# Where a group's extra TensorE products stand in a fused attention and expert kernel: end of the first step or end of the second

## The edit

Inside a stream (0 <= n < last) the first product of each pair moves from the list behind `kt` 0 to the list behind `kt` 1, where it stands behind `rows`. These are `z`, `a`, `n`, `qs`, `ks`, and `k` of a feed-forward sequence. The second of each pair stays behind `kt` 2. Before and behind a stream's groups nothing moves. ScalarE's evacuations of these products follow the list too, so they come behind the exponentials of `kt` 1, and the order in which the ring of score banks is handed out changes with it.

```diff
--- before.py
+++ after.py
@@ -369,23 +369,28 @@
         for qt in range(QT):
             self.put([("max", n, qt, j) for j in range(J)])
 
+    def early_place(self, n):
+
+        return 1 if 0 <= n < self.last else 0
+
     def slot(self, n, kt):
 
         names = []
+        first = kt == self.early_place(n)
         r = n % G
-        if kt == 0 and self.ranked(n) is not None:
+        if first and self.ranked(n) is not None:
             names += [("rank", self.ranked(n))]
         if self.attended(n) is not None:
-            names += [("a" if kt == 0 else "proj", self.attended(n))]
+            names += [("a" if first else "proj", self.attended(n))]
         if self.renormed(n) is not None:
-            names += [("n" if kt == 0 else "gate", self.renormed(n))]
+            names += [("n" if first else "gate", self.renormed(n))]
         if r == 0 and self.has((n + 8) // G):
-            names += [("z" if kt == 0 else "q", (n + 8) // G)]
+            names += [("z" if first else "q", (n + 8) // G)]
         if r == 1 and self.has((n + 7) // G) and not self.ffn((n + 7) // G):
-            names += [("qs" if kt == 0 else "k", (n + 7) // G)]
+            names += [("qs" if first else "k", (n + 7) // G)]
         if r == 2 and self.has((n + 6) // G):
             b = (n + 6) // G
-            names += [("v" if kt else "k" if self.ffn(b) else "ks", b)]
+            names += [("v" if not first else "k" if self.ffn(b) else "ks", b)]
         return names
 
     def group(self, n, kt):
@@ -394,7 +399,7 @@
             names += [("rows", n + 1)]
         if kt == 2 and 2 <= n <= self.last and n % 2 == 0:
             names += [("out", n - 1)]
-        if kt in (0, 2):
+        if kt in (self.early_place(n), 2):
             names += self.slot(n, kt)
         self.groups[n, kt] = names
         if 0 <= n < self.last:
```

## What the kernel has to compute

```
def _layernorm(x, axis=-1, eps=1e-05): ...

def _msa(x, w_qkv, w_proj):            # 16 heads of 8
    attn = softmax(einsum('bhnd,bhmd->bhnm', q, k) / sqrt(8))
    return (attn @ v) @ w_proj

def _moe_mlp(x, gate_w, gate_b, w1, w2):
    logits = xf @ gate_w + gate_b
    one_hot = one_hot(argmax(logits), 8)
    h = gelu(einsum('td,edh->teh', xf, w1))
    return einsum('te,ted->td', one_hot, einsum('teh,ehd->ted', h, w2))

def ffn(x):
    x = x + _msa(_layernorm(x) * ln1_w + ln1_b, w_qkv, w_proj)
    return x + _moe_mlp(_layernorm(x) * ln2_w + ln2_b, gate_w, gate_b, w1, w2)

x = x + 0.5 * ffn(_layernorm(x))
x = x + attention(_layernorm(x))       # rotary embedding, 4 key/value heads
x = x + 0.5 * ffn(_layernorm(x))
```

## Baseline

| | |
|---|---|
| time before, median of 3 | 1447.89 us (1445.42 to 1450.14) |
| the profiled execution: its time, its span | 1446.69 us, 1445.0 us |
| TensorE (PE) busy | 1319.0 us, 91% |
| VectorE (DVE) busy | 1160.8 us, 80% |
| ScalarE (ACT) busy | 1089.6 us, 75% |
| GpSimd (POOL) busy | 761.1 us, 53% |
| granted TensorE clock, mean | 0.974 |
| chain that ended last | PE 46%, DVE 24%, ACT 12%, issue 9%, POOL 4% |

### Its profile

How to read it: one execution, slowest core, us unless ns; L and a number is a source line. 1 busy time by engine, 2 the same in 40 slices (tenths; PEclk the granted TensorE clock), 3 DMA queues, 4 the chain that set the end, 5 groups by cost and what they waited for, 6 DMA issues and landing times.

```text
span 1445.0 us, 35424 instructions
## 1 busy us (share of the span) xinstructions
PE 1319.0 (91%) x12132; PEld 555.2 (38%) x12132; DVE 1160.8 (80%) x1906; ACT 1089.6 (75%) x2316; POOL 761.1 (53%) x1141
## 2 busy tenths in 40 slices
PE   3799999999989887999999989999999999998995
PEld 1123333333239872223333223323333333334895
DVE  6899999999945357988988879999998999994541
ACT  2588888888875563888888868888888888877563
POOL 5535466652237684755575465345455755324753
PEclk9799999999999996999999999999999999999998
DMA  2433322221112313321221122222222222111233
GB/s 82 130 107 97 90 81 74 81 83 47 31 37 73 108 54 115 97 56 48 68 68 57 46 64 72 69 57 57 58 68 59 64 63 74 43 26 43 82 114 114
DMA packets 102079, 103.21 MB, mean 71 GB/s; under 512 B 31600, under 2 KB 73648, under 8 KB 101904
## 3 DMA queue, kind: packets, MB, share of 16 engines
q1 hardware_dynamic: 74080, 60.55, 15.2%
q0 software_dynamic: 21216, 36.63, 8.8%
q10 hardware_dynamic: 6608, 3.79, 0.9%
HBM read 54.81 MB, written 44.01 MB: 68 GB/s over the span
## 4 chain that ended last, share of the span: by engine, by line
PE 46%; DVE 24%; ACT 12%; issue 9%; POOL 4%; DMA 2%; SPq 1%; DVEq 0%; ACTq 0%; POOLq 0%
DVE maxima L1307 19%; PE banks L925 12%; PE banks L912 9%; ACT work L1278 8%; PE banks L891 7%; PE banks L1668 4%; PE banks L1677 4%; PE banks L953 3%; PE banks L979 2%; ACT outT L1118 1%; PE banks L995 1%; DVE stats L1387 1%; POOL sorted_x L735 1%; POOL by_token L1651 1%; DMA by_token<-work 1%
## 5 line engine op out<-in xcount | busy, mean ns | idle before, releaser
L1307 DVE TENSOR_REDUCE maxima<-banks 128x2 f32<-128x1024 f32 x768 | 914.3, 1217 | 118.2 <-PE banks L891 109.2
L1278 ACT ACTIVATE work<-banks 128x512 f32<-128x512 f32 x1536 | 805.5, 602 | 58.5 <-PE banks L912 47.3
L912 PE MATMUL banks<-Q,K 51*128 51x512 bf16 x1536 | 508.5, 387 | 34.4 <-ACT work L1278 21.6
L891 PE MATMUL banks<-K,Q 48*128 48x512 bf16 x1536 | 495.1, 394 | 23.3 <-DVE maxima L1307 14.5
L925 PE MATMUL banks<-work,V 128*18 128x256 f32 x6144 | 482.8, 387 | 6.1 <-ACT outT L1118 2.5
L912 PEld LDWEIGHTS banks<-Q,K 51*128 51x128 bf16 x1536 | 115.3, 93 | 298.4 <-ACT work L1278 115.4
L925 PEld LDWEIGHTS banks<-work,V 128*18 128x18 f32 x6144 | 103.6, 96 | 261.9 <-issue 205.8
L891 PEld LDWEIGHTS banks<-K,Q 48*128 48x128 bf16 x1536 | 105.7, 94 | 152.4 <-issue 71.5
L586 POOL TENSOR_TENSOR full<-full,hi 128x512 f32<-128x512 f32 x40 | 46.2, 1156 | 178.8 <-ACT hi L1139 100.1
L1651 POOL DMA_INDIRECT by_token<-work x76 | 76.5, 1007 | 44.7 <-ACT work L1711 33.7
L1677 PE MATMUL banks<-w,work 128*128 x736 | 99.1, 278 | 0.6 <-ACT work L1711 0.6
(11 more groups left out here) (200 smaller groups left out, 1396.1 us busy)
## 6 DMA issues: line engine op xcount, KB each, us to landing
Q<-q_scratch SPq DMA_DIRECT2D x188, 96.0 KB, 2.2
q_scratch<-hi POOLq DMA_DIRECT2D x100, 128.0 KB, 3.2
K<-k_scratch SPq DMA_DIRECT2D x188, 48.0 KB
K<-k_scratch SPq DMA_DIRECT2D x188, 32.0 KB
k_scratch<-hi POOLq DMA_DIRECT2D x40, 128.0 KB
work<-sorted_x SPq DMA_DIRECT2D x76, 66.0 KB
w<-in_w SPq DMA_DIRECT2D x16, 256.0 KB
N<-by_token SPq DMA_DIRECT2D x14, 256.0 KB, 4.0
```

The source lines that it names most:

```text
L891: fill(nc.tensor.matmul(bank, q4[rows, n % SLOTS, j // 2, qt * P:(qt + 1) * P], k4[rows, n % SLOTS, j // 2, :], start=True, stop=True), "m ...
L912: nc.tensor.matmul(scp[place % EXPS][:, :], k4[rows, n % SLOTS, j // 2, kt * P:(kt + 1) * P], q4[rows, n % SLOTS, j // 2, :], start=True, ...
L1278: nc.scalar.activation(prob[:, kt, j ^ 1, :], scp[plan.scores[x] % EXPS][:, :], ACT.Exp, scale=SCALE).then_inc(s.probs, 1)
L1307: nc.vector.tensor_reduce(c.maxima[:, at:at + 9:8], c.banks[:, k * S:(k + 2) * S].rearrange("p (m n) -> p m n", m=2), AX.X, ALU.max).then_ ...
```

## Timing with the edit

Change in run time: +0.79%.

The changed kernel takes 1458.55 us (median of 5, 1457.91 to 1460.85) against 1447.89 us: a ratio of 1.0079, 95% interval 1.0064 to 1.0095, so 10.7 us slower.

The account below looks back on a forecast made before the run. TensorE was taken to bind the streams most (725 of 760 us busy), with VectorE and ScalarE near their limits. Of 23 us of waits in even groups over half is given back, keeping +8 us: 1456 us, range 1440 to 1471.

Parts of the forecast that it names:

- In an even group TensorE will wait for the copied output: Second step of 46 even groups: without the moved product, TensorE's weighing waits 0.49 us for ScalarE's copy, 23 us in all.
- the share given back: Second step of even groups: exponentials no longer stand behind the moved product's evacuation, which returns over half of 23 us.
- the 115 us that TensorE's loads waited for exponentials: TensorE's existing wait in these steps, taken as partly due to the moved product's evacuation ahead of the second step's exponentials.
- Odd groups unchanged: Odd groups of the streams: moving their products was taken to change nothing, 0 us.
- The other side's argument: Turned maxima sooner, ScalarE's load spread better: 0.1 us saved in 94 groups, 1438 us; chance of over 0.3% faster 0.26.

## Looking back

### Why the prediction was right on the time and wrong on where it is lost

- **Outcome.** Forecast: 1456 us, slower. Measured: 1458.55 us, 10.7 us over the kernel before. Direction and size held.
- **The main cause.** The loss comes from one kind of moved product, the transposes of an attended sequence in every fourth group. With only these moved the kernel took 1460.02 us, and with everything but these moved 1446.91 us, against 1447.3 to 1447.4 us for the kernel before. In 16 of the 20 groups that have them, VectorE enters late, since it has another sequence's statistics to compute in the two steps before. TensorE must wait for it in the first step, and the transposes used to fill that wait for nothing: the first two steps took 5.62 us with them, and 5.64 us in a group that has none. Behind the second step they cost nearly their full 0.66 us, 6.21 us in place of 5.62, because the first step keeps its wait (2.85 us against 2.55 where VectorE isn't late). The third step takes 0.2 us more. TensorE then has two blocks of extra products with one step between, and VectorE, which has caught up, runs out of full banks there; that this makes the third step longer is argued and not shown. The 16 groups grow by 10.9 us in sum.
- **How far VectorE's delay is shown.** With three quarters of the statistics left out (from the fourth sequence of each stream on), the same move made the 16 groups 4.3 us longer in place of 10.9, and the kernel 1.65 us slower in place of 10.7; part of the second figure is that other groups gave back 2.8 us in this pair, in place of 1.7. So the delay carries over half of the loss. With the transposes put ahead of the turned maxima and not behind them the kernel took 1456.39 us, and the groups that have them grew by 8.2 us in place of 12.1, so about a third may be their place behind the maxima. What holds the rest stays open.
- **"In an even group TensorE will wait for the copied output": the wait was right, its price wrong.** The wait appeared where it was forecast, 0.40 to 0.68 us for the forecast 0.49 in the 46 groups, and grew by 20.0 us in all for the forecast 23. But with only the even groups' products moved, the same wait was booked and the kernel took 1446.04 us. In one such group the first two steps came to 6.47 us in place of 6.41, and the last two to 6.30 us in place of 6.66. The second step's exponentials no longer stand behind the evacuation of the moved product, and started 3.52 us behind the group's start in place of 4.78. The prediction saw that return and took it for over half of 23 us, which left 8 us. In the changed kernel it was 18 of 20 us, as the even groups grew by 1.9 us in sum (without the one where a normalised sequence came late), and with only their products moved it was all of it. This is the step that failed: the share given back, the term that was to leave the 8 us. The reading behind it was loose, too: the 115 us that TensorE's loads waited for exponentials were of all steps. In the second steps of even groups, the ones meant, it was 21.1 us before and 22.1 us after (worked out from the starts in the traces), so the return doesn't show in this wait.
- **"Odd groups unchanged": wrong.** The prediction gives no reason for it. The odd groups have the same steps, but VectorE arrives late in 18 of the 48, from work that it did in the two steps before. The groups with n % 4 == 1 did stay the same (-0.3 us in 24 groups), and those with n % 4 == 3 carried everything (+11.3 us in 22 groups).
- **The other side's argument** was that the turned maxima come sooner and ScalarE's load is spread better, for 9 us gained. They did come sooner in the groups with n % 4 of 0, 1 and 2, by 0.3 to 1.0 us behind the group's start (medians), but TensorE's loads waited longer for them, 35.1 us in place of 27.4, and no gain followed: all other groups together gave 1.7 us back, and without the single group where a wait for a normalised sequence shrank from 5.4 to 1.7 us they would have lost 1.6 us.
- **So the right number is luck: it came from two errors that cancel**, a cost of 8 us put where there are 2 at most, and none put where there are 11.
- The busy share of TensorE was 91% before and 90% after, though the kernel became slower. The Trainium skill (Perfetto Trace Analysis, "Identifying the Most-Contended Engine") says that the matmul's busy share is no good measure of how close a kernel is to roofline; no run here measures that distance, but the share doesn't show this loss either. The same section of the Trainium skill advises to optimise the engine with the highest occupancy first, TensorE being judged by other measures than its busy share. VectorE is the busiest beside TensorE at 80%. With 9.9 us of its work left out the kernel before took 1449.06 us, no less, so for this piece of work the measurement goes another way; other work of VectorE was not tried.

### What to carry to other kernels

A product that stands where its engine would wait anyway is free, and it can cost nearly its full time when it is moved: before moving one, compare steps that have it with steps that don't (here 5.62 us against 5.64, and 6.21 us after the move). In a loop whose rounds take turns with extra work, cut the trace by round before pricing a move, since equal-looking rounds can differ in how late a neighbour engine arrives. A newly booked wait isn't a loss until the round that holds it has grown; the one booked here grew by 20.0 us over 46 rounds, and with only these rounds changed the kernel took 1446.04 us against 1447.40. A wait can also stand under two names, as this one did (13.5 us under the copy, 11.0 us under "issue"), so the idle time ahead of the waiting instruction is the figure to compare.

### What the runs showed of the hardware that was not expected

Nothing of the hardware itself. The mean granted clock was 1.00 in all 22 groups with n % 4 == 3, in both kernels. It was lower in the first group of each stream (0.70 to 0.78) and in the group that holds the long wait for a normalised sequence (0.82 before, 0.89 after). Unexpected was how exactly the rounds repeat: six groups of the changed kernel with the same products took 11.98 us each, and their counterparts before 11.20 us each, so a difference of 0.1 us can be read in one group of a trace, where the whole kernel's time varies by 5 us from run to run.
